# A gated cross-attention block on one core: gelu kept in PSUM, its high part copied by ScalarE, and a reordered first chunk

## The chip, the core and the metric

The kernel runs on one core of one Trainium2 chip. A core has five engines that run their own instruction streams and wait for each other by semaphores: TensorE (PE in the profile, its weight loads PEld), VectorE (DVE), ScalarE (ACT), GpSimd (POOL) and SyncE (SP), which here starts the transfers. SBUF is the on-chip memory, PSUM the accumulator memory, 8 banks of 512 float32 for each of 128 partitions. The metric is the device time of one execution in microseconds.

## What is computed

```python
def _L0_ffn_ref(h, W_fc, b_fc, A_fc, B_fc, W_proj, b_proj, A_proj, B_proj):
    h = qat_lora_linear(h, W_fc, b_fc, A_fc, B_fc)      # 256 -> 1024
    h = jax.nn.gelu(h, approximate=False)
    return qat_lora_linear(h, W_proj, b_proj, A_proj, B_proj)   # 1024 -> 256
def qat_lora_linear(x, W, b, A, B):
    Wq = fake_quant_weight(W)        # round(W / s) * s, s = max|W| / 127, clipped
    return x @ Wq.T + b + 2 * (x @ A.T) @ B.T
x = x + tanh(g_xattn) * attention(layernorm(x), ctx, ctx, mask, Wq, bq, Wk, bk, Wv, bv, Wo, bo)
x = x + tanh(g_ffn) * _L0_ffn_ref(layernorm(x), ...)
```

x is 2 x 1024 x 256 float32, the context 2 x 64 x 256; there are 16 heads of depth 16, and LoRA has rank 16.

## The kernel before

The 2048 rows of x are worked on in four chunks of 512, c = 0 to 3. Every engine's program is written out by hand; nothing is scheduled by a planner. What an engine does next is the next line of its own program, and PSUM is handed round by a fixed table: `bank_sequence` lists every use of every bank in order, `claim` on TensorE waits until the earlier use of that bank was freed (`bank_free`), `done` tells the reader that it is full (`bank_full`).

A chunk has an attention part and a feed-forward part, and the two overlap: while TensorE does the attention of chunk c, it also does the down projection of chunk c-1.

- Attention: scores of 8 units go to banks 0 to 3, four at a time. VectorE adds the mask (`mask_scores`, L683) and takes the row maxima (`row_maxima`, L689), GpSimd subtracts them (`shift`, L310), TensorE transposes (`transpose_shifted`, L1007), ScalarE takes the exponential (L431). Then come denominators (L1016) and weighted values (L1023) in two halves m, the normalisation on VectorE (L695, L697, L701) and the output projection (`project`, L1033).
- Up projection (`up`): 8 blocks f of 128 hidden columns. A block is two matmuls of the high part of the input (`up_high`, L1059), two of the low part (`up_low`, L1063) and, issued two blocks later, one for LoRA (`up_lora`, L1070), after which the bank is full. The banks of the blocks are `UP_BANKS` = 7, 4, 5, 6, 7, 4, 5, 6. The scores of the next chunk stand behind block 1 and block 4.
- Gelu and split: matmuls run in a form that keeps fewer bits, so each hidden value is kept as a high and a low part. ScalarE writes the gelu to one of four SBUF slots (`hidden`, which lie in the memory of wfc_sb, L603). GpSimd frees the bank as soon as that is done and copies the slot to `h_hi` (`hidden_high`, L328). VectorE subtracts to get `h_lo` (`hidden_low`, L728) and frees the slot (`h_split`).
- Down projection (`down`, L1079): for each tile t of 128 rows two halves of four blocks, each block with h_hi and h_lo; then a small transpose and the LoRA part (`turn_t2`, L1087, `finish_down`, L1095), and `gated_ffn` (L741) on VectorE.

In the first chunk the weights are prepared as well. VectorE takes the largest weight (L649), TensorE spreads it, VectorE makes the scale (L655 to L662), GpSimd rounds and clips in two halves (`round_weights`, L321, L323), ScalarE takes the rounding constant off (L455, L460), TensorE transposes (`transpose_wfc`, L941, `transpose_wproj`, L962) and ScalarE copies back (L471, L478). `lora_parts` on GpSimd (L297 to L304) splits the B matrices, `transpose_bfc` (L950) and `transpose_bproj` (L979) turn them.

## Time and profile before

| | us |
|---|---|
| median of 2 runs (209.90 to 210.16) | 210.03 |
| the profiled execution, its own time | 210.74 |
| its span, from first to last instruction | 208.8 |
| TensorE busy | 179.6 |
| VectorE busy | 141.7 |
| ScalarE busy | 107.3 |
| GpSimd busy | 105.7 |
| mean granted TensorE clock (1 is full speed) | 0.975 |

The span is counted from the first instruction to the last; 1.9 us of the execution's time lie around it. A timeline row gives start, length, engine, line, operation, output and input, and in brackets how long the engine stood before it and who released it. A row of the lines view groups all instructions of a line. TensorE's matmuls are pipelined, so rows of one engine can overlap.

### The profile page before, as it was taken

Reading aid. Unit: us, or ns where it says so; the run is one execution under the profiler, and the core shown is the slowest. Engines: PE = TensorE matmul, PEld = TensorE weight load, DVE = VectorE, ACT = ScalarE, POOL = GpSimd, SP = SyncE. Lnnn points to the kernel's source line nnn. Section 1 sums busy time; section 2 is a strip of 40 time slices with the busy share of each in tenths; the row PEclk is TensorE's granted clock in tenths of the full one; section 3 lists DMA queues with packets and bytes.
Section 4 is the critical chain, followed back from the end, with each engine's and each line's share of the span. In section 5 each row is a group of like instructions: output and inputs, shape, how many; then the busy total and the mean of one; then the engine's idle time right before and its main releaser. Section 6 shows DMA issues by size and latency. Waiting matters only on the chain.

```text
span 208.8 us, 3423 instructions
## 1 busy us (share of the span) xinstructions
PE 179.6 (86%) x1229; PEld 133.2 (64%) x1229; DVE 141.7 (68%) x279; ACT 107.3 (51%) x187; POOL 105.7 (51%) x142
## 2 busy tenths in 40 slices
PE   6796498769999799699997799799978986979992
PEld 3665363357677765586776656667757556857991
DVE  3649932677489977585689957765899555953724
ACT  3243229775656966735257565552475661235521
POOL 3429930664957965339169653084478700443700
PEclk9999589988999999999999999999999999999999
DMA  5998000000006000000000000000000000010002
GB/s 177 239 252 285 13 0 0 6 0 0 0 5 201 0 3 25 25 0 25 28 0 2 3 25 0 28 25 25 0 5 0 0 28 25 0 52 0 3 0 101
DMA packets 10010, 8.38 MB, mean 40 GB/s; under 512 B 3165, under 2 KB 9722, under 8 KB 9994
## 3 DMA queue, kind: packets, MB, share of 16 engines
q1 hardware_dynamic: 9538, 8.03, 12.3%
q10 hardware_dynamic: 456, 0.14, 0.4%
q8 instruction: 10, 0.16, 0.3%
q14 instruction: 6, 0.05, 0.1%
HBM read 6.07 MB, written 2.10 MB: 39 GB/s over the span
## 4 chain that ended last, share of the span: by engine, by line
PE 63%; DVE 16%; ACT 8%; issue 7%; POOL 3%; DMA 2%; DVEq 0%; POOLq 0%; ACTq 0%
PE ps L1079 9%; PE ps L1059 7%; PE ps L1033 6%; PE ps L1063 6%; PE ps L886 5%; DVE shifted L683 5%; PE ps L1007 4%; PE ps L996 4%; PE ps L1016 3%; DVE row_max L689 3%; PE ps L877 3%; PE ps L1023 3%; PE ps L1070 3%; PE ps L1047 2%; DMA x_front<-in_x 2%
## 5 line engine op out<-in xcount | busy, mean ns | idle before, releaser
L1079 PE MATMUL ps<-wprojT,h_hi 128*128 128x288 f32 x128 | 36.5, 309 | 4.3 <-POOLq L327 2.2
L728 DVE TENSOR_TENSOR h_lo<-wfc_sb,h_hi 128x512 fp32r<-128x512 f32 x32 | 32.1, 1007 | 9.7 <-POOL h_hi L328 9.7
L310 POOL TENSOR_TENSOR shifted<-shifted,row_max 128x512 f32<-128x512 f32 x32 | 34.0, 1085 | 5.5 <-DVE row_max L689 5.5
L328 POOL TENSOR_SCALAR h_hi<-wfc_sb 128x512 fp32r<-128x512 f32 x32 | 23.5, 740 | 25.3 <-ACT wfc_sb L603 25.3
L603 ACT ACTIVATE wfc_sb<-ps,bias_cols,wscale 128x512 f32<-128x512 f32 x32 | 24.3, 778 | 20.4 <-PE ps L1070 18.1
L1079 PE MATMUL ps<-wprojT,h_lo 128*128 128x288 f32 x128 | 34.7, 295 | 0.0
L1079 PEld LDWEIGHTS ps<-wprojT,h_hi 128*128 128x128 f32 x128 | 24.1, 188 | 5.9 <-POOLq L327 3.1
L1079 PEld LDWEIGHTS ps<-wprojT,h_lo 128*128 128x128 f32 x128 | 24.1, 188 | 0.1
L431 ACT ACTIVATE probsT<-ps 128x512 f32<-128x512 f32 x32 | 18.7, 596 | 10.0 <-PE ps L1007 9.7
L1007 PE MATMUL ps<-ident,shifted 128*128 128x128 f32 x128 | 19.7, 283 | 3.6 <-POOL shifted L310 2.3
L277 POOL TENSOR_TENSOR var_eps<-moments,epsilon 128x2 f32<-128x2 f32 (+1 forms) x13 | 2.6, 197 | 37.9 <-DVE moments L629 37.9
L1059 PE MATMUL ps<-x2T_hi,wfcT 128*128 128x512 f32 x64 | 20.7, 413 | 0.6 <-DVE t L723 0.6
L1007 PEld LDWEIGHTS ps<-ident,shifted 128*128 128x128 f32 x128 | 14.6, 143 | 10.2 <-POOL shifted L310 6.6
L683 DVE TENSOR_TENSOR shifted<-ps,mask_neg 128x512 f32<-128x512 f32 x32 | 20.5, 682 | 0.6 <-PE ps L996 0.5
L1033 PE MATMUL ps<-wo_sb,oT 128*128 128x256 f32 x64 | 16.8, 408 | 4.8 <-DVE oT L701 4.8
L689 DVE TENSOR_REDUCE row_max<-shifted 128x8 f32<-128x512 f32 x32 | 20.7, 677 | 0.1
L1063 PE MATMUL ps<-x2T_lo,wfcT 128*128 128x512 f32 x64 | 19.8, 400 | 0.0
L1033 PEld LDWEIGHTS ps<-wo_sb,oT 128*128 128x128 f32 x64 | 11.9, 196 | 10.2 <-DVE oT L701 7.1
L444 ACT ACTIVATE t_rows<-ps,lora_gain 128x128 f32<-128x128 f32 x16 | 5.8, 364 | 16.7 <-PE ps L1079 16.7
L1059 PEld LDWEIGHTS ps<-x2T_hi,wfcT 128*128 128x128 f32 x64 | 10.7, 188 | 5.7 <-POOLq L327 1.7
L1063 PEld LDWEIGHTS ps<-x2T_lo,wfcT 128*128 128x128 f32 x64 | 11.8, 188 | 2.9
L886 PE MATMUL ps<-xnT,wq_sb 128*128 128x512 f32 x28 | 13.4, 602 | 0.0
(142 smaller groups left out, 320.1 us busy)
## 6 DMA issues: line engine op xcount, KB each, us to landing
wfc_sb<-in_L_ffn_W_fc SPq DMA_DIRECT2D x1, 1024.0 KB, 8.8
wproj_sb<-in_L_ffn_W_proj SPq DMA_DIRECT2D x1, 1024.0 KB, 8.3
wproj_sb<-in_x SPq DMA_DIRECT2D x2, 512.0 KB, 4.0
out<-x_front SPq DMA_DIRECT2D x8, 128.0 KB, 1.7
out<-wproj_sb SPq DMA_DIRECT2D x8, 128.0 KB, 1.7
x_front<-in_x SPq DMA_DIRECT2D x2, 256.0 KB, 3.6
x_front<-in_x SPq DMA_DIRECT2D x1, 512.0 KB, 5.2
wk_sb<-in_L_xattn_Wk SPq DMA_DIRECT2D x1, 256.0 KB, 3.9
```

The lines of the kernel that those rows point to most:

```text
L310: nc.gpsimd.tensor_tensor(scores, scores, row_max[:, u].unsqueeze(2).broadcast_to([P, HH, KC]), ALU.subtract)\
L328: nc.gpsimd.tensor_scalar(h_hi[:, f], hidden[:, f % HIDDEN_SLOTS], 1.0, 0.0, ALU.mult, ALU.add)\
L603: nc.scalar.activation(hidden[:, f % HIDDEN_SLOTS], bank(key), ACT.Gelu, bias=bfc_cols[:, f:f + 1], scale=wscale[:, 0:1]).then_inc(hidden_ ...
L683: nc.vector.tensor_tensor(shifted[:, u], bank(key).rearrange("p (t j k) -> p t j k", t=T, j=2), mask_neg[:, tiles].unsqueeze(2).broadcast_ ...
L689: nc.vector.tensor_reduce(row_max[:, u], shifted[:, u].rearrange("p t j k -> p (t j) k"), AX_X, ALU.max)\
L728: nc.vector.tensor_tensor(h_lo[:, f], hidden[:, f % HIDDEN_SLOTS], h_hi[:, f].bitcast(F32), ALU.subtract).then_inc(h_split, 1)
L886: last = nc.tensor.matmul(dst, wq_sb[:, k, m * P:(m + 1) * P], xnT[:, k], start=(k == 0), stop=(k == KD - 1))
L1007: last = nc.tensor.transpose(dst[:, t * P:(t + 1) * P], shifted[:, u, t].rearrange("p j k -> p (j k)"), ident[:])
L1033: last = nc.tensor.matmul(dst[:, t % 2 * D:(t % 2 + 1) * D], oT[:, m, t * P:(t + 1) * P], wo_sb[:, m], start=(m == 0 and t % 2 == 0), stop ...
L1059: nc.tensor.matmul(dst, wfcT[:, k, f * P:(f + 1) * P], x2T_hi[:, k], start=(k == 0), stop=False)
L1063: nc.tensor.matmul(bank(("up", c, f)), wfcT[:, k, f * P:(f + 1) * P], x2T_lo[:, k], start=False, stop=False)
L1079: last = nc.tensor.matmul(dst[:, 0:DOWN], h[:, f, t * P:(t + 1) * P], wprojT[:, f], start=(f == 0 and n == 0), stop=(f == FC - 1 and n == ...
```

## The change

In the feed-forward part:

- `gelu` writes its result back into the PSUM bank. ScalarE itself then copies the bank to `h_hi`, one block behind its gelus. VectorE subtracts `h_hi` from the bank, and this increments `bank_free`. The SBUF slots, their wait `h_split` and GpSimd's copies are gone.
- GpSimd's 8 shifts of the next chunk follow in one row.
- `UP_BANKS` is as it was. The shifted transposes use banks 5 and 6 instead of 7 and 4, the down projection all four.

In the attention part two shifted transposes come earlier, the first half of the down projection of tile 2 later, and the normalisation of m = 1 stands ahead of `gated_ffn` of tile 1 on VectorE. In the first chunk W_fc is loaded and searched for its maximum in two halves, earlier; the rows of B come last among the loads; values are computed earlier; `lora_parts` on GpSimd moves behind the rounding of W_fc; the transposes of the LoRA parts move behind the exponentials; the two transposes of W_proj move into the up projection; ScalarE gates the bias row bo ahead of the first queries; TensorE issues 8 more idle matmuls at the start.

```diff
-SHIFT_BANKS = (7, 4)
-DOWN_BANKS = (5, 6)
+SHIFT_BANKS = (5, 6)
+DOWN_BANKS = (7, 4, 5, 6)
+INPUT_BANKS = (7, 4)
 UP_BANKS = (7, 4, 5, 6, 7, 4, 5, 6)
...
-            def hidden_high(c, f):
-                pool.wait_ge(hidden_ready, nth(c, FC, f))
-                pool.sem_inc(freed(("up", c, f)), 1)
-                nc.gpsimd.tensor_scalar(h_hi[:, f], hidden[:, f % HIDDEN_SLOTS], 1.0, 0.0, ALU.mult, ALU.add)\
-                    .then_inc(h_hi_ready, 1)
...
+            def gelu(c, f):
+                key = ("up", c, f)
+                wait_full(act, key)
+                nc.scalar.activation(bank(key), bank(key), ACT.Gelu, bias=bfc_cols[:, f:f + 1], scale=wscale[:, 0:1])\
+                    .then_inc(hidden_ready, 1)
+
+            def hidden_high(c, f):
+                act.wait_ge(hidden_ready, nth(c, FC, f))
+                nc.scalar.activation(h_hi[:, f], bank(("up", c, f)), ACT.Copy).then_inc(h_hi_ready, 1)
...
                 if c == 0:
+                    act.preload_act_table(ACT.Gelu)
                     unround_wproj(0)
-                for f in range(FC):
-                    key = ("up", c, f)
-                    wait_full(act, key)
-                    if c * FC + f >= HIDDEN_SLOTS:
-                        act.wait_ge(h_split, nth(c, FC, f) - HIDDEN_SLOTS)
-                    nc.scalar.activation(hidden[:, f % HIDDEN_SLOTS], bank(key), ACT.Gelu,
-                                         bias=bfc_cols[:, f:f + 1], scale=wscale[:, 0:1]).then_inc(hidden_ready, 1)
...
+                    unround_wproj(1)
+                gelu(c, 0)
+                for f in range(1, FC):
+                    gelu(c, f)
+                    hidden_high(c, f - 1)
+                    if c == 0 and f in (1, 2):
+                        read_wprojT(f - 1)
+                hidden_high(c, FC - 1)
...
             def hidden_low(c, f):
                 dve.wait_ge(h_hi_ready, nth(c, FC, f))
-                nc.vector.tensor_tensor(h_lo[:, f], hidden[:, f % HIDDEN_SLOTS], h_hi[:, f].bitcast(F32),
-                                        ALU.subtract).then_inc(h_split, 1)
+                key = ("up", c, f)
+                nc.vector.tensor_tensor(h_lo[:, f], bank(key), h_hi[:, f].bitcast(F32), ALU.subtract)\
+                    .then_inc(freed(key), 1)
...
                 t2_low(c - 1, 1)
+                normalise(c, 1)
                 gated_ffn(c - 1, 1)
-                normalise(c, 1)
...
                 transpose_wfc(0)
+                transpose_wfc(1)
+                transpose_bproj()
                 for pair in range(2):
                     project(0, 1, pair)
+                spread_wproj_max()
                 transpose_normed("xT", 0, 1, range(T))
-                transpose_wfc(1)
-                spread_wmax(1)
+                transpose_bfc(0)
+                transpose_bfc(1)
                 queries(1, 0)
```

**TensorE, up projection of the second chunk.** From the LoRA matmul behind block 3 to the one behind block 5 (in the new program L1079 is `up_high`, L1083 `up_low`, L1090 `up_lora`, L1016 the scores). Before:

```order
L1070 MATMUL ps<-t,bfcT 128x512
L1059 MATMUL ps<-x2T_hi,wfcT 128x512 [waits x2hi_ready,bank_free7]
L1059 MATMUL ps<-x2T_hi,wfcT 128x512 [waits x2hi_ready]
L1063 MATMUL ps<-x2T_lo,wfcT 128x512 x2
L1070 MATMUL ps<-t,bfcT 128x512
L996 MATMUL ps<-k_blocks,qT 128x128 [waits bank_free2,bank_free1,bank_free3,bank_free0]
L996 MATMUL ps<-k_blocks,qT 128x128 x15
L1059 MATMUL ps<-x2T_hi,wfcT 128x512 [waits x2hi_ready,bank_free4]
L1059 MATMUL ps<-x2T_hi,wfcT 128x512 [waits x2hi_ready]
```

After:

```order
L1090 MATMUL ps<-t,bfcT 128x512
L1079 MATMUL ps<-x2T_hi,wfcT 128x512 [waits x2hi_ready,bank_free7]
L1079 MATMUL ps<-x2T_hi,wfcT 128x512 [waits x2hi_ready]
L1083 MATMUL ps<-x2T_lo,wfcT 128x512 x2
L1090 MATMUL ps<-t,bfcT 128x512
L1016 MATMUL ps<-k_blocks,qT 128x128 [waits bank_free2,bank_free1,bank_free3,bank_free0]
L1016 MATMUL ps<-k_blocks,qT 128x128 x15
L1079 MATMUL ps<-x2T_hi,wfcT 128x512 [waits x2hi_ready,bank_free4]
L1079 MATMUL ps<-x2T_hi,wfcT 128x512 [waits x2hi_ready]
```

No instruction moved here; block 4 still waits for bank_free7 and block 5 for bank_free4, but other instructions now raise these.

**ScalarE, the same place.** Before, the gelus (L603):

```order
L603 ACTIVATE wfc_sb<-ps,bias_cols,wscale 128x512 [waits h_split,bank_full7]
L603 ACTIVATE wfc_sb<-ps,bias_cols,wscale 128x512 [waits h_split,bank_full4]
L603 ACTIVATE wfc_sb<-ps,bias_cols,wscale 128x512 [waits h_split,bank_full5]
L603 ACTIVATE wfc_sb<-ps,bias_cols,wscale 128x512 [waits h_split,bank_full6]
L603 ACTIVATE wfc_sb<-ps,bias_cols,wscale 128x512 [waits h_split,bank_full7]
```

After, gelu (L507, output in PSUM) and the high part (L512):

```order
L507 ACTIVATE ps<-ps,bias_cols,wscale 128x512 [waits bank_full7]
L507 ACTIVATE ps<-ps,bias_cols,wscale 128x512 [waits bank_full4]
L512 ACTIVATE h_hi<-ps 128x512 [waits hidden_ready]
L507 ACTIVATE ps<-ps,bias_cols,wscale 128x512 [waits bank_full5]
L512 ACTIVATE h_hi<-ps 128x512 [waits hidden_ready]
L507 ACTIVATE ps<-ps,bias_cols,wscale 128x512 [waits bank_full6]
L512 ACTIVATE h_hi<-ps 128x512 [waits hidden_ready]
L507 ACTIVATE ps<-ps,bias_cols,wscale 128x512 [waits bank_full7]
L512 ACTIVATE h_hi<-ps 128x512 [waits hidden_ready]
```

Each gelu but the first is now followed by the copy of the block before it.

**GpSimd, first chunk.** From the mask on. Before (L297 to L304 are `lora_parts`, L310 the shifts):

```order
L338 TENSOR_SCALAR mask_neg<-mask_neg 128x512 [waits mask_loaded]
L297 TENSOR_SCALAR bproj_parts<-bproj_lora 128x2x32 [waits lora_b_loaded]
L297 TENSOR_SCALAR bproj_parts<-bproj_lora 128x2x32
L298 TENSOR_SCALAR bfc_parts<-bfc_lora 128x32x16
L302 TENSOR_TENSOR bproj_parts<-bproj_lora,bproj_parts 128x2x32 [waits parts_high]
L302 TENSOR_TENSOR bproj_parts<-bproj_lora,bproj_parts 128x2x32
L304 TENSOR_TENSOR bfc_parts<-bfc_lora,bfc_parts 128x32x16
L310 TENSOR_TENSOR shifted<-shifted,row_max 128x512 [waits max_ready] x8
L277 TENSOR_TENSOR var_eps<-moments,epsilon 128x4 [waits moments_ready0]
L281 TENSOR_TENSOR rstd<-var_eps,minus_half 128x4 [waits var_eps_ready0]
L286 TENSOR_SCALAR minus_mean<-moments 128x4
L290 TENSOR_TENSOR mean_off<-minus_mean,rstd 128x4 [waits rstd_ready0,minus_mean_ready]
```

After (L321 adds the gated bias to x, L315 the shifts, L326 and L328 round W_fc, L302 begins `lora_parts`):

```order
L337 TENSOR_SCALAR mask_neg<-mask_neg 128x512 [waits mask_loaded]
L321 TENSOR_TENSOR x_front<-x_front,bo_gated 128x512 [waits normed_ready0,rows_gated]
L321 TENSOR_TENSOR x_front<-x_front,bo_gated 128x512
L315 TENSOR_TENSOR shifted<-shifted,row_max 128x512 [waits max_ready] x8
L326 TENSOR_SCALAR wfc_sb<-wfc_sb,wscale_inv 128x1024 [waits wscale_ready]
L328 TENSOR_SCALAR wfc_sb<-wfc_sb 128x1024 [waits wfc_rounded]
L326 TENSOR_SCALAR wfc_sb<-wfc_sb,wscale_inv 128x1024 [waits wscale_ready]
L328 TENSOR_SCALAR wfc_sb<-wfc_sb 128x1024 [waits wfc_rounded]
L282 TENSOR_TENSOR var_eps<-moments,epsilon 128x4 [waits moments_ready0]
L286 TENSOR_TENSOR rstd<-var_eps,minus_half 128x4 [waits var_eps_ready0]
L291 TENSOR_SCALAR minus_mean<-moments 128x4
L295 TENSOR_TENSOR mean_off<-minus_mean,rstd 128x4 [waits rstd_ready0,minus_mean_ready]
```

The LoRA parts moved from ahead of the shifts to behind the rounding, and the bias is added ahead of the shifts.

## Rows read from the trace of the kernel before

**Rows 1.** The page, part 1: busy us (share of span) xinstructions
```profile
PE 179.6 (86%) x1229; PEld 133.2 (64%) x1229; DVE 141.7 (68%) x279; ACT 107.3 (51%) x187; POOL 105.7 (51%) x142
```

**Rows 2.** Windows, a middle chunk: length, then busy time of each engine
```profile
97.85:141.88 44.03, 40.25 (x285) 29.85 (x285) 33.28 (x64) 23.84 (x42) 22.89 (x29) 1.00 0.04 13
```

**Rows 3.** Timeline, last chunk, TensorE: start, length, line; blocks 4 and 7
```profile
189.67 0.64 PE L1059 MATMUL ps<-x2T_hi,wfcT 128*128 128x512 f32 x2
...
193.19 0.64 PE L1059 MATMUL ps<-x2T_hi,wfcT 128*128 128x512 f32 x2
```

**Rows 4.** Timeline, up projection of the second chunk
```profile
103.15 0.78 ACT L603 ACTIVATE wfc_sb<-ps,bias_cols,wscale 128x512 f32<-128x512 f32 x1 [2.72 <-PE ps L1070]
...
104.11 0.65 PE L1059 MATMUL ps<-x2T_hi,wfcT 128*128 128x512 f32 x2
104.12 0.62 POOL L328 TENSOR_SCALAR h_hi<-wfc_sb 128x512 fp32r<-128x512 f32 x1 [4.67 <-ACT wfc_sb L603]
104.31 0.78 ACT L603 ACTIVATE wfc_sb<-ps,bias_cols,wscale 128x512 f32<-128x512 f32 x1 [0.39 <-PE ps L1070]
...
104.77 0.69 DVE L728 TENSOR_TENSOR h_lo<-wfc_sb,h_hi 128x512 fp32r<-128x512 f32 x1 [1.04 <-POOL h_hi L328]
...
106.49 0.73 PE L1059 MATMUL ps<-x2T_hi,wfcT 128*128 128x512 f32 x2
...
107.96 0.78 ACT L603 ACTIVATE wfc_sb<-ps,bias_cols,wscale 128x512 f32<-128x512 f32 x1 [1.69 <-PE ps L1070]
...
108.93 0.64 PE L1059 MATMUL ps<-x2T_hi,wfcT 128*128 128x512 f32 x2
```

**Rows 5.** Lines: xcount, busy us and mean ns of one, idle before
```profile
L728 DVE TENSOR_TENSOR h_lo<-wfc_sb,h_hi 128x512 fp32r<-128x512 f32 x32 | 32.1, 1007 | 9.7 <-POOL h_hi L328 9.7
L603 ACT ACTIVATE wfc_sb<-ps,bias_cols,wscale 128x512 f32<-128x512 f32 x32 | 24.3, 778 | 20.4 <-PE ps L1070 18.1 <-DVE h_lo L728 2.4
...
L328 POOL TENSOR_SCALAR h_hi<-wfc_sb 128x512 fp32r<-128x512 f32 x32 | 23.5, 740 | 25.3 <-ACT wfc_sb L603 25.3
...
L717 DVE TENSOR_TENSOR x2T_lo<-ps,x2T_hi 128x512 fp32r<-128x512 f32 x8 | 5.2, 687 | 1.7 <-ACT x2T_hi L588 1.7
...
L588 ACT ACTIVATE x2T_hi<-ps 128x512 fp32r<-128x512 f32 x8 | 4.3, 594 | 0.6 <-PE ps L877 0.5
```

**Rows 6.** Timeline, first chunk
```profile
15.19 0.45 POOL L297 TENSOR_SCALAR bproj_parts<-bproj_lora 128x64 fp32r<-128x64 f32 x2 [3.69 <-DMA bproj_lora<-in_L_ffn_B_proj]
...
18.08 8.05 POOL L310 TENSOR_TENSOR shifted<-shifted,row_max 128x512 f32<-128x512 f32 x8
...
24.07 1.09 PE L950 MATMUL ps<-ident,bfc_parts 128*128 128x128 f32 x4 [3.00 <-DVEq L675]
...
37.86 1.12 POOL L321 TENSOR_SCALAR wfc_sb<-wfc_sb,wscale_inv 128x1024 f32<-128x1024 f32 x1 [10.01 <-DVE wscale_inv L660]
...
42.83 2.51 POOL L316 TENSOR_TENSOR x_front<-x_front,bo_gated 128x512 f32<-128x512 f32 x2
...
53.31 1.50 PE L1059 MATMUL ps<-x2T_hi,wfcT 128*128 128x512 f32 x4
...
68.86 0.40 PE L1079 MATMUL ps<-wprojT,h_hi 128*128 128x288 f32 x1 [0.92 <-ACT wprojT L478]
```

**Rows 7.** The chain that ended last: start us, us, what
```profile
44.40 2.66 PE ps L1033 x8
...
125.36 1.00 PE ps L1016 x8
...
131.91 1.99 PE ps L1033 x8
```

**Rows 8.** Windows with the granted clock after POOL's column
```profile
17.60:21.30 3.70, 1.54 (x12) 1.06 (x10) 3.70 (x7) 1.02 (x2) 3.70 (x5) 0.99 0.81 320
...
24.07:28.10 4.03, 4.03 (x13) 3.20 (x14) 3.89 (x9) 1.20 (x2) 3.62 (x7) 0.50 0.00 0
...
173.00:177.00 4.00, 2.41 (x15) 2.04 (x14) 2.39 (x5) 0.00 (x0) 0.00 (x0) 1.00 0.09 33
```

## What the change is predicted to do

> **What bounds the kernel now.** The shares of busy time come first: TensorE works 179.6 of 208.8 us [rows 1], so no change of order can save more than the 29.2 us in which it rests. The windows by stage say where that rest lies. A middle chunk (97.85 to 141.88, from the start of one up projection to the next) has 40.25 busy of 44.03 [rows 2]. So from the second chunk on the kernel is bound by TensorE, and whatever holds TensorE goes straight into the time. VectorE and GpSimd have spare time there; the first 54 us have the rest of the idle time.
>
> The timeline of one up projection then shows how TensorE is fed. Eight blocks f of five 512-column matmuls go through only four PSUM banks, 7, 4, 5, 6, 7, 4, 5, 6. In the last chunk, where nothing lies between them, blocks 4 to 7 start at 189.67 to 193.19, one each 1.17 us [rows 3]. Block 4 needs the bank of block 0. Today that is free as soon as ScalarE's gelu has read it: gelu 0 runs 103.15 to 103.93, block 4 starts at 104.11, 0.18 later [rows 4]. The hand-over is already just in time.
>
> **The change, part by part.**
>
> *1. The bank is now freed three steps later.* The gelu stays in PSUM; ScalarE copies the high part out of the bank; VectorE takes the low part out of the bank, and only its increment frees it. ScalarE's order is gelu 0, gelu 1, high 0, gelu 2, high 1 and so on. So block f+4 waits for low f, which waits for high f, which stands behind gelu f+1 on ScalarE. Gelu f+1 needs the bias-and-LoRA matmul of f+1, and TensorE issues that at the end of block f+3. From block 4 on, every block therefore waits for a whole round trip that starts at the end of the block just before it. The order of matmuls inside the up projection is as it was, and the four banks are too.
>
> The round trip, block start to next block start: 1.47 until gelu can start (a block that begins from rest: 106.49 to 107.96 [rows 4]), gelu 0.75 (between its mean 0.78 and the pace of three in a row; in PSUM it isn't in the trace), high part 0.59 (the ScalarE copy PSUM to SBUF of x2T_hi, 594 ns), 0.03 hand-over (POOL ends at 104.74, VectorE starts at 104.77), low part 0.69 (the same subtraction from PSUM, x2T_lo, 687 ns), 0.18 to TensorE [rows 4, 5]. Sum 3.71 us against 1.17 today: 2.54 more for each block.
>
> Middle chunk: gelu 1 starts at 104.31, so block 4 starts at 104.31 + 0.75 + 0.59 + 0.03 + 0.69 + 0.18 = 106.55 instead of 104.11, +2.4. Between blocks 4 and 5 stand the scores, so that pair takes 2.38 today (104.11 to 106.49) and 3.71 then, +1.3. Blocks 5 to 7 take 2.44 today (106.49 to 108.93 [rows 4]) and 7.42 then, +5.0. Together **+8.7**.
>
> Last chunk: block 4 +2.4 as there; blocks 5, 6, 7 have no scores between them [rows 3] and add 3 x 2.54 = 7.6. Together **+10.0**, and behind it lies only TensorE's own work.
>
> What softens it afterwards: TensorE rests less between its first down half and the shifts, but the low part of block 7 comes late (ScalarE still has three gelus and four high parts when block 7's matmuls end: some 4.6 us, and the table load for the exponentials stands behind them), so next to nothing is won there. The second half of the attention wins more. From the second denominators to the second projection 6.55 us pass today (125.36 to 131.91 [rows 7]), because the gated output of tile 1 stands ahead of the normalisation on VectorE. With it behind, TensorE's own work fills about 5.1 of them: -1.5 a chunk, of which the middle ones give back 0.7 because a down half that stood ahead now follows. I take -0.8 for each middle chunk and -1.7 for the last attention. In the first chunk the two wproj transposes move into the stalls and the 0.92 us wait for their copy goes [rows 6]; with a gelu 0 that starts later behind a table load and two copies I take -1.3 for it.
>
> Sum of part 1: (8.7 - 1.3) + (8.7 - 0.8) + (8.7 - 1.7) + 10.0 = **+32.3**.
>
> *2. What leaves other engines.* GpSimd loses 32 copies (23.5 us) and VectorE's low part falls from 1007 to about 687 ns, 10.2 us in all [rows 5]. ScalarE gains 32 x 0.59 = 19 us. The first two are at nothing: both engines have idle time in each stage, TensorE's work hides it. Uncovered they would be worth at most TensorE's idle in a middle chunk, 3.8 us [rows 2].
>
> *3. The first chunk.* Today TensorE stands 3.0 us at 24.07 for a bank that VectorE frees behind all row maxima, the rounding of W_fc starts at 37.86 when the scale is there, [rows 6], and the projection's second half starts at 44.40 [rows 7]. In the changed order no transposes of LoRA parts stand among the exponentials, and the first normalisation no longer waits for them: it can come soon after the last shift (18.08 + 8.05 = 26.13). I put the scale near 30; four rounding passes, 4.97 long today (37.86 to 42.83), end near 35. Then GpSimd has the input's deviations (an estimate of 1.6) and the LoRA parts (15.19 to 18.08, 2.9 [rows 6]) ahead of the transpose that TensorE now runs before the second half of the projection: 39.5 to 40. That gives about -4.5 at 44.40, and the up projection, 8.9 later at 53.31, comes about as much earlier. Against it, ScalarE's gating of the bias row now waits for a load ahead of the first queries: up to 1 us, inside the estimate. Bounds: 0 (the new wait for the LoRA parts eats it all) and -8 (all that the scale gains, 37.86 to 30). I take **-4.5**.
>
> *4. The clock.* In the stalls TensorE works about 1.5 of each 3.7 us. The granted clock was 0.99 while TensorE was busy 1.54 of 3.70 us (17.60 to 21.30), and 0.50 (the 1.2 GHz level) in 24.07 to 28.10 behind it, although work had resumed; with 2.41 of 4.00 busy at 173 to 177 it stayed at 1.00 [rows 8]. The stalls look like the first. At the low level a block takes up to twice its 1.17, so the round trip grows by about 1.0. With two blocks at it in three chunks and three in the last: +9, and 1.5 for the down projection that begins at the low level in the tail (in the others it hides behind the low part of block 7). Bounds 0 and +18 (every stalled block and 2 us behind each). I take **+10**.
>
> Sum against the profiled execution's own 210.7: 210.7 + 32.3 - 4.5 + 10 = 248.5, and 247.8 against the median 210.03 (0.7 lower). I say 247.5.
>
> **Two sentences of the Trainium skill.** The page "ScalarE: Activation LUTs" (Step-by-step: what each stage is for) says that ScalarE reaches PSUM faster than SBUF as a destination, which would speak for the gelu in place, and limits it to kernels where TensorE can spare the PSUM. No row here has ScalarE write PSUM; were gelu 0.1 shorter for it, 16 round trips would save 1.6 us. The page "PSUM — Partial Sum Buffer" (Summary: rules for kernel authors) asks that PSUM be evacuated promptly; today's just-in-time hand-over agrees with that, and the change does the opposite.
>
> **Rivals.**
> - *The clock holds at its full level.* The stalls are short and each holds a burst of matmuls; the 173 to 177 stretch also had rests [rows 8]. Then 247.5 - 10 = 237.5.
> - *The ScalarE and VectorE steps on one bank slow each other or gelu in place is dear.* For it: nothing in the trace does this. Against: the copies from PSUM run at an even 594 ns. At twice the gelu's price 16 round trips give +12: 260.
> - *The stall is covered and the change is a gain.* It decides if block f+4 waits less than 0.3 us for its bank: then 15 of the 29.2 us of rest could go (head 4.5, 3.6 per chunk): about 196 to 203. For it: VectorE and GpSimd stop holding each other. Against: the order on TensorE and ScalarE leaves no way round, since high f can't run before gelu f+1 and that not before block f+3 is done. The stalls would have to be 0.3 instead of 2.5.
> - *Nothing to be seen*: the head gains 8 and more, and the stalls are a fourth of what I say. No row supports it.
>
> **How the numbers follow.** Clock falls: 0.66 (243 to 256). Clock holds: 0.24 (232 to 242). Dear PSUM steps: 0.06 (256 to 266). Gain: 0.02. Near no change: 0.02. The likeliest gives 247.5. Eight in ten need the first two: 234 to 257, which takes in a head between 0 and -8. By over 2% (4.2 us, about what a measurement of this kernel can tell from none): slower 0.96, same 0.02, faster 0.02.
>
> **What would show it.** In the up projection of each chunk: the first high matmul of blocks 4 to 7 idle some 2.2 us with VectorE's low part as releaser, block starts 3.7 apart or 4.7 where the clock column shows 0.5; TensorE's idle near 60 us instead of 29. Right for the head: second projection half near 40 with a wait for GpSimd just ahead. Wrong: blocks 1.2 to 2 us apart, a full clock in the stalls (10 us less), or gelu far from 0.75.

## The result, and the profile after

| | before | after |
|---|---|---|
| median, us | 210.27 (209.77 to 214.39, 10 runs) | 258.70 (256.35 to 262.58, 11 runs) |
| ratio | | 1.228, 95% interval 1.223 to 1.233 |
| span of the profiled execution | 208.8 | 257.6 (its own time 259.36) |
| mean granted TensorE clock | 0.975 | 0.854 |

A kernel's executions differ by some us with the granted clock (before: eight at 209.8 to 210.6, two at 214); medians here are of all of them, ratios leave out those over 1.5% above the kernel's fastest.

The change costs 48 us. I had said 247.5 and a range up to 257: the direction and the mechanism of the hand-over were right, the first chunk was wrong, and the sum was 11 us short and outside the range.

Part 1 of the page answers to [rows 1], and the groups of part 5 to [rows 5] (after the shapes: count, busy us and mean ns of one, idle before it and its releaser).

```profile
PE 200.8 (78%) x1238; PEld 146.6 (57%) x1238; DVE 131.8 (51%) x280; ACT 122.2 (47%) x219; POOL 82.0 (32%) x110
...
L736 DVE TENSOR_TENSOR h_lo<-ps,h_hi 128x512 fp32r<-128x512 f32 x32 | 21.9, 689 | 62.2 <-ACT h_hi L512 62.2
L507 ACT ACTIVATE ps<-ps,bias_cols,wscale 128x512 f32<-128x512 f32 x32 | 24.1, 753 | 56.7 <-PE ps L1090 56.7
L1079 PE MATMUL ps<-x2T_hi,wfcT 128*128 128x512 f32 x64 | 26.8, 514 | 27.7 <-DVE h_lo L736 25.4
L1099 PE MATMUL ps<-wprojT,h_hi 128*128 128x288 f32 x128 | 40.1, 334 | 3.9 <-DVE h_lo L736 3.9
...
L512 ACT ACTIVATE h_hi<-ps 128x512 fp32r<-128x512 f32 x32 | 18.6, 599 | 0.0
```

TensorE is busy 21 us longer with nearly the same work (9 small matmuls more), because matmuls ran at the low clock (the high matmuls of the up projection, L1079 here: 514 ns each, 413 before), and it stands 56.8 us instead of 29.2. Of that, 25.4 us are one wait: the first high matmul of a block (L1079) for VectorE's low part (L736). Gelu in place takes 753 ns, 778 to SBUF; the low part from PSUM 689 instead of 1007.

The chain of work that ended last goes through this wait. Its pieces in the second chunk's up projection (start us, us, what) answer to [rows 4]:

```profile
125.86 0.73 PE ps L1079 x2
126.60 0.47 PE ps L1083 x2
127.07 0.24 PE ps L1090
127.33 0.75 ACT ps L507
128.08 0.52 ACT h_hi L512
128.63 0.70 DVE h_lo L736
129.38 0.74 PE ps L1079 x2
...
132.89 1.22 PE ps L1079 x2
...
137.47 4.21 PE ps L1099 x16
```

A block's matmuls (three rows), its gelu, the high part of the block before, its low part, and only then the next block: a ring of 3.52 us where the kernel before starts a block each 1.17. At 137.47 the first 16 matmuls of the down projection take 4.21 us; 16 more at the full clock take 2.12 (158.87).

The last chunk on TensorE, which answers to [rows 3], and the windows of the same stretch (the number behind POOL's column is the granted clock):

```profile
226.69 0.74 PE L1079 MATMUL ps<-x2T_hi,wfcT 128*128 128x512 f32 x2 [2.08 <-DVE h_lo L736]
...
230.69 1.22 PE L1079 MATMUL ps<-x2T_hi,wfcT 128*128 128x512 f32 x2 [2.08 <-DVE h_lo L736]
...
235.28 1.22 PE L1079 MATMUL ps<-x2T_hi,wfcT 128*128 128x512 f32 x2 [2.08 <-DVE h_lo L736]
...
222.00:226.00 4.00, 2.59 (x10) 1.80 (x10) 0.06 (x1) 2.02 (x3) 0.00 (x0) 1.00 0.00 0
226.00:230.00 4.00, 1.92 (x5) 1.00 (x5) 0.69 (x2) 1.27 (x2) 0.00 (x0) 0.68 0.00 0
230.00:234.00 4.00, 2.50 (x5) 1.50 (x5) 0.64 (x1) 0.77 (x2) 0.00 (x0) 0.50 0.00 0
```

The clock is 1.00 in the window with the first stall and 0.50 (the 1.2 GHz level) from 230 on; the blocks are then 4.6 apart.

The first chunk, with rows of three engines, answers to [rows 6]:

```profile
12.85 0.51 ACT L491 ACTIVATE bo_gated<-bo_gated,gates_tanh 128x256 f32<-128x256 f32 x1 [3.07 <-DMA bo_gated<-in_L_xattn_bo]
...
13.86 1.17 PE L1016 MATMUL ps<-k_blocks,qT 32*128 32x128 f32 x32 [2.46 <-ACT qT L415]
...
31.56 1.12 POOL L326 TENSOR_SCALAR wfc_sb<-wfc_sb,wscale_inv 128x1024 f32<-128x1024 f32 x1 [4.50 <-DVE wscale_inv L667]
...
38.27 0.45 POOL L302 TENSOR_SCALAR bproj_parts<-bproj_lora 128x64 fp32r<-128x64 f32 x2
...
41.24 0.69 PE L999 MATMUL ps<-ident,bproj_parts 128*128 128x128 f32 x2 [2.93 <-POOL bfc_parts L309]
41.73 3.62 PE L1053 MATMUL ps<-wo_sb,oT 128*128 128x256 f32 x8
...
49.61 1.66 PE L970 MATMUL ps<-ident,bfc_parts 128*128 128x128 f32 x8 [2.65 <-DVE wmax_all L662]
...
56.11 1.50 PE L1079 MATMUL ps<-x2T_hi,wfcT 128*128 128x512 f32 x4
```

The scale is there at 31.5 (before 37.9), as hoped. But the second half of the projection starts at 41.73, behind a 2.93 wait for the LoRA parts, and takes 3.62 us; then TensorE stands 2.65 for the row maximum of W_proj, with whose bank the transposes of B_fc are to be written; the up projection starts at 56.11 (before 53.31).

**Where the 48.8 us of span lie.** A mark that every kernel has is the first matmul of the layer's input with A_fc in each up projection (the start of its LoRA part; L1067 here, L1047 before). Its times cut the span into a first chunk, three periods and a tail:

| us | first chunk | period 1 | period 2 | period 3 | tail |
|---|---|---|---|---|---|
| before | 54.65 | 43.97 | 44.04 | 41.91 | 24.2 |
| after | 57.45 | 56.24 | 53.90 | 51.78 | 38.2 |
| difference | +2.8 | +12.3 | +9.9 | +9.9 | +14.0 |
| predicted | -4.5 | +9.4 | +9.9 | +9.0 | +14.5 |

(The predicted row adds, from its steps: 8.7 - 1.3 + 2, 8.7 - 0.8 + 2, 8.7 - 1.7 + 2, and 10 + 3 + 1.5; the sum on record rounds the clock's 10.5 to 10.) The last three are within 1 us. The miss is 7.3 in the first chunk and 2.9 in the period behind it. The marks are of one execution of each kernel.

### The profile page after: what moved, and what is told of

Its sections match the earlier page's. It is cut to its first block, busy times and chain, and to the rows that moved or that the text cites. A ratio compares the mean times of both kernels' runs of the same rounds, so it can differ in the third digit from the quotient of the medians.

```text
span 257.6 us, 3384 instructions
## 1 busy us (share of the span) xinstructions
PE 200.8 (78%) x1238; PEld 146.6 (57%) x1238; DVE 131.8 (51%) x280; ACT 122.2 (47%) x219; POOL 82.0 (32%) x110
## 4 chain that ended last, share of the span: by engine, by line
PE 62%; ACT 13%; DVE 10%; POOL 5%; issue 5%; DMA 3%; SPq 1%; DVEq 0%; ACTq 0%
PE ps L1099 13%; PE ps L1079 10%; PE ps L1083 7%; PE ps L897 5%; DVE h_lo L736 5%; PE ps L1053 5%; ACT ps L507 5%; PE ps L1027 5%; PE ps L1090 3%; DMA bo_gated<-in_L_xattn_bo 3%; ACT h_hi L512 3%; PE ps L1036 3%; PE ps L1016 3%; PE ps L888 2%; POOL rstd L286 2%
## 5 line engine op out<-in xcount | busy, mean ns | idle before, releaser
L315 POOL TENSOR_TENSOR shifted<-shifted,row_max 128x512 f32<-128x512 f32 x32 | 32.8, 1043 | 79.3 <-DVE row_max L696 79.3
L736 DVE TENSOR_TENSOR h_lo<-ps,h_hi 128x512 fp32r<-128x512 f32 x32 | 21.9, 689 | 62.2 <-ACT h_hi L512 62.2
L507 ACT ACTIVATE ps<-ps,bias_cols,wscale 128x512 f32<-128x512 f32 x32 | 24.1, 753 | 56.7 <-PE ps L1090 56.7
L1079 PE MATMUL ps<-x2T_hi,wfcT 128*128 128x512 f32 x64 | 26.8, 514 | 27.7 <-DVE h_lo L736 25.4
L1099 PE MATMUL ps<-wprojT,h_hi 128*128 128x288 f32 x128 | 40.1, 334 | 3.9 <-DVE h_lo L736 3.9
L1099 PE MATMUL ps<-wprojT,h_lo 128*128 128x288 f32 x128 | 37.9, 317 | 0.0
L1079 PEld LDWEIGHTS ps<-x2T_hi,wfcT 128*128 128x128 f32 x64 | 12.4, 225 | 38.0 <-DVE h_lo L736 32.8
L1099 PEld LDWEIGHTS ps<-wprojT,h_hi 128*128 128x128 f32 x128 | 26.9, 210 | 6.2 <-DVE h_lo L736 3.9
L1099 PEld LDWEIGHTS ps<-wprojT,h_lo 128*128 128x128 f32 x128 | 26.8, 210 | 0.2
L1083 PE MATMUL ps<-x2T_lo,wfcT 128*128 128x512 f32 x64 | 24.5, 481 | 0.0
L512 ACT ACTIVATE h_hi<-ps 128x512 fp32r<-128x512 f32 x32 | 18.6, 599 | 0.0
L1083 PEld LDWEIGHTS ps<-x2T_lo,wfcT 128*128 128x128 f32 x64 | 14.7, 233 | 3.9
L742 DVE TENSOR_TENSOR t<-ps,t 64x128 fp32r<-64x128 f32 x16 | 4.7, 294 | 23.2 <-ACT t L447 22.9
L1090 PE MATMUL ps<-t,bfcT 128*128 128x512 f32 x32 | 15.7, 542 | 0.0
L1016 PE MATMUL ps<-k_blocks,qT 32*128 32x128 f32 x256 | 11.5, 319 | 4.9 <-ACT qT L415 2.5
```

The source lines that it names most:

```text
L315: nc.gpsimd.tensor_tensor(scores, scores, row_max[:, u].unsqueeze(2).broadcast_to([P, HH, KC]), ALU.subtract)\
L507: nc.scalar.activation(bank(key), bank(key), ACT.Gelu, bias=bfc_cols[:, f:f + 1], scale=wscale[:, 0:1])\
L512: nc.scalar.activation(h_hi[:, f], bank(("up", c, f)), ACT.Copy).then_inc(h_hi_ready, 1)
L736: nc.vector.tensor_tensor(h_lo[:, f], bank(key), h_hi[:, f].bitcast(F32), ALU.subtract)\
L1079: nc.tensor.matmul(dst, wfcT[:, k, f * P:(f + 1) * P], x2T_hi[:, k], start=(k == 0), stop=False)
L1083: nc.tensor.matmul(bank(("up", c, f)), wfcT[:, k, f * P:(f + 1) * P], x2T_lo[:, k], start=False, stop=False)
```

## The experiments

Ratios are to the kernel before, with 95% intervals. "Slots" is the hand-over of before: gelu to an SBUF slot, the bank given back right after it. The marks of all kernels, as in the table above (of the traced execution; the median is of all):

| us | median | first chunk | period 1 | period 2 | period 3 | tail |
|---|---|---|---|---|---|---|
| a_old_split | 216.55 | 54.33 | 47.67 | 44.68 | 41.91 | 24.2 |
| b_slots_scalar | 219.16 | 58.65 | 49.79 | 43.23 | 41.49 | 24.2 |
| c_high_own | 220.88 | 57.12 | 48.28 | 44.44 | 41.67 | 26.8 |
| h_before_psum | 271.20 | 57.67 | 62.08 | 57.81 | 56.67 | 37.2 |
| e_idle_last | 254.39 | 56.97 | 55.80 | 53.90 | 51.74 | 33.5 |
| d_wmax_bank3 | 257.17 | 55.41 | 57.64 | 53.91 | 51.79 | 38.2 |
| f_head | 254.48 | 51.64 | 56.01 | 54.49 | 51.70 | 38.3 |
| n_after_head | 250.74 | 50.84 | 55.77 | 53.91 | 51.77 | 38.2 |
| i_wproj_old | 259.53 | 54.83 | 58.77 | 54.55 | 51.79 | 38.3 |
| l_slots_wproj | 212.94 | 56.54 | 43.62 | 44.72 | 41.92 | 24.2 |
| g_head_slots | 207.99 | 51.70 | 43.64 | 44.67 | 41.88 | 24.2 |
| j_own_head | 213.41 | 52.11 | 47.06 | 44.46 | 41.68 | 26.9 |
| k_head_busy | 207.04 | 51.49 | 43.62 | 44.70 | 41.91 | 24.2 |
| m_lora_early | 203.06 | 47.00 | 43.64 | 43.62 | 43.23 | 24.2 |

### The hand-over

**a_old_split**: the changed kernel with the whole old hand-over.

```diff
-nc.scalar.activation(bank(key), bank(key), ACT.Gelu, ...)
+nc.scalar.activation(hidden[:, f % HIDDEN_SLOTS], bank(key), ACT.Gelu, ...)
-# ScalarE: h_hi from the bank, one block behind
+pool.sem_inc(freed(("up", c, f)), 1)
+nc.gpsimd.tensor_scalar(h_hi[:, f], hidden[:, f % HIDDEN_SLOTS], 1.0, 0.0, ALU.mult, ALU.add)
```

> The changed kernel with the old hand-over put back: gelu into an SBUF slot, the bank freed when gelu is done, the high part copied by GpSimd (interleaved with the shifts as before), the low part from SBUF. Loads, first chunk, bank tables and attention order stay as changed. Theory 1 (the loss is the bank held until the low part is taken, and the low clock that its stalls cause): blocks 1.17 us apart again, clock near full from the second chunk on, 210 us (206 to 214), made of the head's +3 and about -1 for each attention. Rival 2 (a good part of the loss sits in the new order of loads, first chunk and attention): 225 or more.

216.55 (214.51 to 216.71), 1.028 (1.021 to 1.035). So the hand-over is 42 of the 48 us; the tail is back at 24.2 and periods 2 and 3 are within 0.7 of before. What stays is slower than before and not equal to it, 2.5 above my range: 3.7 us in period 1, and a first chunk no shorter than before. In the traces its first chunk is 3.1 us shorter than the changed kernel's, though nothing that a alters runs before the mark; behind the first mark it is 41.7 us shorter.

**b_slots_scalar**: slots and the bank freed at the gelu, but the high part still by ScalarE, one block behind:

```diff
+nc.scalar.activation(hidden[:, f % HIDDEN_SLOTS], bank(key), ACT.Gelu, ...)
+pool.sem_inc(freed(("up", c, f)), 1)
-nc.scalar.activation(h_hi[:, f], bank(("up", c, f)), ACT.Copy)
+nc.scalar.activation(h_hi[:, f], hidden[:, f % HIDDEN_SLOTS], ACT.Copy)
```

**c_high_own**: everything as changed, PSUM held, but each high part directly behind its own gelu:

```diff
-gelu(c, 0)
-for f in range(1, FC):
-    gelu(c, f)
-    hidden_high(c, f - 1)
+for f in range(FC):
+    gelu(c, f)
+    hidden_high(c, f)
```

> The changed kernel with gelu into an SBUF slot and the bank freed when gelu is done, but the high part still copied by ScalarE, one block behind its gelus, now from the slot. This parts who holds the bank from who does the copies. Theory 1 (holding the bank): blocks back at about 1.2 us, 212 us (208 to 218); ScalarE's 1.3 us a block lies a little over TensorE's 1.17. Rival 1 (ScalarE's 19 us of added copies are the bound): stays above 240.

> The changed kernel with one thing moved: on ScalarE each high copy stands directly behind its own gelu instead of behind the next one. PSUM is still held until the low part. Theory 1: the round trip then spans two blocks, 3.7 us for two instead of one, so blocks from 4 on stand about 1.85 apart instead of 3.5 to 4.6; clock full; 223 us (217 to 230). Rival 1 (ScalarE's work or PSUM access as such): no change, 255 or more.

b: 219.16 (218.18 to 219.45), 1.042 (1.036 to 1.048), 1.2 above the range; ScalarE's added copies are not the bound. c: 220.88 (220.09 to 222.22), 1.052 (1.045 to 1.058). This is the clearest pair: to free the bank early (b) takes away 39.5 us, to leave the bank held and only swap two instructions on ScalarE (c) takes away 37.8. The loss needs both, the held bank and a high part that waits behind the next gelu; either one alone leaves 9 to 11 us over the kernel before, most of it in the first chunk and period 1. The second chunk of c on TensorE:

```profile
112.08 0.73 PE L1077 MATMUL ps<-x2T_hi,wfcT 128*128 128x512 f32 x2 [1.03 <-DVE h_lo L734]
...
114.54 0.73 PE L1077 MATMUL ps<-x2T_hi,wfcT 128*128 128x512 f32 x2
...
115.81 0.63 PE L1077 MATMUL ps<-x2T_hi,wfcT 128*128 128x512 f32 x2
...
118.17 0.73 PE L1077 MATMUL ps<-x2T_hi,wfcT 128*128 128x512 f32 x2 [1.03 <-DVE h_lo L734]
```

Two waits of 1.03, where the changed kernel has three of 2.08 and one of 0.38 behind the scores, and the mean clock stays at 0.957.

**h_before_psum**: the kernel before with the changed hand-over alone:

```diff
-nc.scalar.activation(hidden[:, f % HIDDEN_SLOTS], bank(key), ACT.Gelu, ...)
+nc.scalar.activation(bank(key), bank(key), ACT.Gelu, ...)
+if f: hidden_high(c, f - 1)      # ScalarE, from the bank
-nc.vector.tensor_tensor(h_lo[:, f], hidden[...], h_hi[:, f], ALU.subtract).then_inc(h_split, 1)
+nc.vector.tensor_tensor(h_lo[:, f], bank(key), h_hi[:, f], ALU.subtract).then_inc(freed(key), 1)
```

> The kernel before, with the one part alone: Gelu in place in PSUM, the high part copied by ScalarE one block behind, the low part taken from PSUM by VectorE, which gives the bank back. Orders of attention, loads and weights are those of before. Theory (the held bank is nearly the whole loss): 210.3 + 42 = 250 to 253 (246 to 257), with four starts 3.5 us apart in each chunk and the up projection of the first chunk still at 53 to 54. Rival (the held bank hurts mainly together with the new order of attention, whose shifts and down banks follow it): 225 to 240.

271.20 (267.81 to 274.00), 1.277 (1.272 to 1.282): 14 us above the range of the theory, and further from the rival. 3.0 of it lie in the first chunk, where nothing is changed up to the mark. Its trace has, at the start of the second chunk's down projection, a wait of 3.62 us where the changed kernel waits 1.23:

```profile
138.89 1.22 PE L1054 MATMUL ps<-x2T_hi,wfcT 128*128 128x512 f32 x2 [2.08 <-DVE h_lo L723]
...
145.86 0.61 PE L1074 MATMUL ps<-wprojT,h_hi 128*128 128x288 f32 x1 [3.62 <-DVE h_lo L723]
```

The down projection of before uses banks 5 and 6, the banks of blocks 6 and 7, whose low parts are the last. In the first chunk the transposes of W_proj wait for the banks of blocks 4 and 5 as well (2.17 and 1.75). The changed bank table (down projection in 7, 4, 5, 6; W_proj in 0 and 1) shortens the first and avoids the second. Beside a held bank the whole rest of the change is worth 10 us by the ratios (1.277 to 1.228; 12.5 in the medians), beside slots it costs 6 (1.028). How much of this is the banks of the down projection no run tells apart; W_proj's part is in i_wproj_old below.

### The clock

**e_idle_last**: 24 idle matmuls fill part of each of the last chunk's four stalls.

```diff
 for f in range(EARLY, FC):
+    if c == LAST and f >= 4:
+        keep_busy(24)      # matmul(ps[:, 3, 0:P], ident_bf, ident_bf)
     up_high(c, f)
```

> The changed kernel, with 24 idle TensorE matmuls (bf16 identity by identity, written to bank 3, which the last chunk does not use until its down products) put ahead of each of blocks 4 to 7 of the last up projection, where TensorE stands 2.08 us. Nothing that is computed changes. Theory (the short stalls themselves bring the clock from 1.00 to 0.50, and the low clock then lengthens the round trip from 3.5 to 4.6 us): the clock stays at 1.00 in the last chunk, the blocks start 3.5 us apart, the stretch from the last up projection to the end falls from 39.3 to about 35 us, and the time from 258.7 to 254.5 (253 to 256). Rival (the clock falls for another reason, or the low clock costs nothing because VectorE and ScalarE set the pace): no change, 258.2 to 259.5, or above it by up to 3 us because the idle matmuls at a low clock run past the stall.

254.39 (251.42 to 255.94), 1.204 (1.192 to 1.216).

```profile
223.50 1.51 PE L1148 MATMUL ps<-ident_bf 128*128 128x128 bf16 x24
225.74 0.73 PE L1079 MATMUL ps<-x2T_hi,wfcT 128*128 128x512 f32 x2 [0.72 <-DVE h_lo L736]
...
229.24 0.73 PE L1079 MATMUL ps<-x2T_hi,wfcT 128*128 128x512 f32 x2 [0.72 <-DVE h_lo L736]
...
232.75 0.73 PE L1079 MATMUL ps<-x2T_hi,wfcT 128*128 128x512 f32 x2 [0.72 <-DVE h_lo L736]
...
226.00:230.00 4.00, 3.28 (x32) 2.61 (x32) 0.69 (x1) 1.26 (x2) 0.00 (x0) 1.00 0.02 4
230.00:234.00 4.00, 3.27 (x32) 2.40 (x31) 0.69 (x1) 1.26 (x2) 0.00 (x0) 1.00 0.00 0
```

TensorE still waits for VectorE, now 0.72 behind 1.51 of idle work. The clock stays at 1.00, the blocks are 3.5 apart instead of 4.6, and the tail falls by 4.7 us, from 38.2 to 33.5. That the stalls bring the clock down, and that this costs 4.7 there, is shown.

The page "TensorE: Matmul & The Clock Gate" of the Trainium skill (A second HAM failure mode: psum-queue depth-cycling) tells of a kernel that cycles through PSUM banks, rests briefly between groups of matmuls and so goes back and forth between the two clock levels. This trace agrees: 1.00, 0.62, 1.00, 0.85, 0.50 in five windows of the second chunk's stalls.

### The first chunk

**d_wmax_bank3**: the row maximum of W_proj in another bank.

```diff
-... ("bprojT", 4), (("wmaxT", 1), 5)]
+... ("bprojT", 4), (("wmaxT", 1), 3)]
```

> The changed kernel with the spread maximum of W_proj in bank 3 instead of bank 5, so that the transposes of the LoRA parts no longer wait in TensorE's row until VectorE has read that maximum (a wait of 2.65 us at 49.6 in the changed kernel). Theory 3 (this wait and the low clock around it are what turned the expected gain of the first chunk into a loss): the up projection of the first chunk starts 3 to 4 us earlier, 254.5 us (252 to 256.5). Rival 3 (TensorE would wait elsewhere for the same chain, the input of the second layer norm): less than 1 us.

257.17 (254.82 to 258.76), 1.220 (1.211 to 1.230): -1.5 in the medians, which the intervals (1.223 to 1.233 for the changed kernel) don't tell from none, and -2.0 in the mark. The rows behind the LoRA parts say more:

```profile
43.91 3.62 PE L1053 MATMUL ps<-wo_sb,oT 128*128 128x256 f32 x8
...
54.08 1.50 PE L1079 MATMUL ps<-x2T_hi,wfcT 128*128 128x512 f32 x4
```

This execution came 2.2 us later to the projection (43.91 against 41.73), after a front with a later bias row and a lower clock. From there to the up projection it takes 10.17 us instead of 14.38: the wait for bank 5 and the low clock behind it are worth 4.2 us in this stretch, a little more than I expected.

**f_head**: that, and the second half of the output projection ahead of what waits for the LoRA parts.

```diff
 transpose_wfc(0)
+project(0, 1, 0); project(0, 1, 1)
 transpose_wfc(1)
-transpose_bproj()
-project(0, 1, 0); project(0, 1, 1)
 spread_wproj_max()
+transpose_bproj()
```

> The changed kernel, with two things undone in the order of the first chunk: the second half of the output projection stands ahead of the second transposes of W_fc and of the transposes of B_proj (it stood behind both), and the row maximum of W_proj goes to bank 3 and not to bank 5, which the transposes of B_fc need. Theory (the shorter attention of the first chunk was given back in waits behind the LoRA parts on GpSimd, 2.93 us, and behind bank 5, 2.65 us, and in the low clock around them): the up projection of the first chunk starts at 50 to 51.5 and not at 56.7, and the time falls to 252.5 (250 to 255). Rival (the loads or the weight scale set the first chunk, and these waits only take the place of others): the start moves by under 2 us, 256.5 to 259.

254.48 (253.85 to 255.37), 1.210 (1.207 to 1.214): -4.2, inside the range; the mark is 5.8 earlier, 0.6 of it already at the scale (31.01 against 31.56).

```profile
36.18 1.99 PE L1053 MATMUL ps<-wo_sb,oT 128*128 128x256 f32 x8 [1.17 <-DVE oT L708]
...
40.69 0.44 PE L999 MATMUL ps<-ident,bproj_parts 128*128 128x128 f32 x2 [1.96 <-POOL bfc_parts L309]
...
43.84 1.65 PE L970 MATMUL ps<-ident,bfc_parts 128*128 128x128 f32 x8
...
50.31 1.50 PE L1079 MATMUL ps<-x2T_hi,wfcT 128*128 128x512 f32 x4
```

The projection takes 1.99 us instead of 3.62, at the full clock, 5.5 us sooner. The wait for bank 5 is gone, the one for GpSimd's LoRA parts is 1.96 and now delays only transposes.

**n_after_head**: two moves more. GpSimd makes the LoRA parts before it rounds W_fc, in the 4.5 us in which it waits for the scale; ScalarE gates the bias row behind the first queries.

```diff
+lora_parts()
 for half in range(2):
     round_weights(0, half, ...)
 inverse_deviation(0, slice(0, T), 3); mean_offsets(1)
-lora_parts()
@@ ScalarE
-gate_row(bo_gated, 0)
 first_queries_out(0); first_queries_out(1)
+gate_row(bo_gated, 0)
```

> f_head (254.5) with the same two moves. Theory (the shorter attention is worth what I took, 4.5 us, once nothing of the weight preparation stands in the way): up projection of the first chunk at 48.5 to 49.5 (before 53.3, changed kernel 56.1, f_head 50.3), 253 (251 to 254.5). Rival (the first chunk is bound by the loads and the scale): no change against f_head, 254 to 255.

250.74 (248.01 to 252.25), 1.189 (1.182 to 1.195), 3.7 less than f_head and just below the range. The traced execution took 252.25, with the mark only 0.8 earlier than f_head's: the scores start 2.0 sooner (11.35), but the second half of the projection takes 3.25 us at a low clock instead of 1.99. With these four places set right the changed kernel's first chunk is even so 3.8 us shorter than before (50.84 against 54.65).

### W_proj in the first up projection

**l_slots_wproj** and **i_wproj_old** put the transposes of W_proj back behind blocks 6 and 7 in banks 7 and 4, its second conversion behind gelu 1, and the Gelu table into the attention: l on a_old_split, i on the changed kernel.

```diff
-order += [(("wprojT", n), n) for n in range(2)]          # between the scores
+order += [(("wprojT", 0), 7), (("wprojT", 1), 4)]        # behind them
-if c == 0 and f in (2, 3): transpose_wproj(f - 2)
+if c == 0: transpose_wproj(0)    # behind block 7; transpose_wproj(1) behind the last LoRA matmul
+if c == 0 and f == 1: unround_wproj(1)
+if c == 0 and f == 6: read_wprojT(0)
```

> a_old_split (hand-over of before) with W_proj's transposes, banks and the Gelu table of before, and nothing else. It splits the 8.5 us between a_old_split (216.5) and g_head_slots (208). Theory (the two undone things are independent; the first period falls from 47.7 to 44 us, the start of the first up projection stays at 53): 213 (211 to 215). Rival (the projection order and bank 3 are all of it): 216 to 217.5.

> The changed kernel, with one part of the reordered first up projection undone: the transposes of W_proj go to banks 7 and 4 behind the last blocks again (they were between blocks 2, 3 and 4 in banks 0 and 1), the second conversion of W_proj stands behind gelu 1, and the Gelu table is loaded in the attention. Theory (with banks held by the hand-over, this order must wait for the low parts of blocks 4 to 7, as it did in h_before_psum, so that the changed place was right here and is not what made the first period 3 us longer than I said): gelu 0 comes 2 us sooner, the W_proj part costs 5 us more at the end, 261 (258.5 to 264). Rival (the changed place is a loss of 4 us here too, as the slot kernels suggest: first period 47.7 in a_old_split, 43.6 in g_head_slots): 254.5 (253 to 256).

l: 212.94 (211.63 to 216.54), 1.012 (1.008 to 1.016); period 1 from 47.67 to 43.62, as expected, though the up projection before it started at 55.2 and not 53. i: 259.53 (259.37 to 259.92), 1.236 (1.234 to 1.238); its period 1 grows from 56.24 to 58.77. So beside slots the new place of W_proj costs 4 us, beside held banks it gains 2.5. In the changed kernel it still has a price, which these rows show:

```profile
67.17 0.75 ACT L507 ACTIVATE ps<-ps,bias_cols,wscale 128x512 f32<-128x512 f32 x1 [1.35 <-PE ps L1090]
...
68.33 1.02 ACT L475 ACTIVATE wprojT<-ps 128x1024 fp32r<-128x1024 bf16 x1
...
69.56 1.37 PE L1016 MATMUL ps<-k_blocks,qT 32*128 32x128 f32 x32 [2.42 <-issue]
70.86 1.22 PE L1079 MATMUL ps<-x2T_hi,wfcT 128*128 128x512 f32 x2
```

The copy of W_proj that frees bank 1 stands on ScalarE behind gelu 2 (68.33), the second half of the scores waits for it 2.42 us on TensorE (the profile calls it "issue"; it starts 0.2 after that copy ends), and from 70.86 on the clock is low for three blocks, not two. This reading of the 2.9 us that period 1 is over the forecast comes from the rows; no run takes the price away and keeps the banks held.

### Versions

**g_head_slots** is a_old_split with f_head and the old W_proj; **k_head_busy** adds 16 idle matmuls in each of the two stalls ahead of the projection's second half; **m_lora_early** adds to that the two moves of n_after_head; **j_own_head** is the same idea with gelu kept in PSUM: c_high_own, f_head's order and the old W_proj.

```diff
+keep_busy(16)      # matmul(ps[:, 4, 0:P], ident_bf, ident_bf), in k and m
 transpose_wfc(0)
+keep_busy(16)
 project(0, 1, 0); project(0, 1, 1)
```

> The changed kernel with the hand-over of before (Gelu to a slot in SBUF, bank given back at once, high part on GpSimd, as in a_old_split), with the two things of f_head, and with the transposes of W_proj, their banks (7 and 4) and the Gelu table where the kernel before had them. Theory: the first chunk's up projection starts at 47 to 49 (a_old_split 53, before 53.3), the first period is back near 44 to 45 us (a_old_split 47.7), and the rest stands as in a_old_split: 216.5 - 5 - 3 = 208.5 (205 to 212), at or a little under the kernel before. Rival (the new order of the attention costs time itself in every chunk): 213 to 217.

> g_head_slots with 16 idle TensorE matmuls (bf16 identity by identity, bank 4, free there) in each of the two stalls of 1.3 and 1.2 us of the first chunk, ahead of the transposes of W_fc and of the second half of the output projection. Nothing that is computed changes. Theory (the clock of 0.5 from 36 to 46 us comes from these stalls): the projection's second half takes 2.0 and not 3.45 us, the up projection starts 2 us sooner, 205.5 (203 to 207). Rival (the clock falls behind the attention whatever TensorE does in the stalls): 207.5 to 209.

> k_head_busy (205.7 at best, median 207.0) with two more moves in the first chunk: GpSimd makes the LoRA parts before it rounds W_fc, in the 4.5 us in which it waits for the scale, and ScalarE gates the output-projection bias row behind the first queries, not ahead of them. Theory (these two places hold the rest of the first chunk): the scores start at 12.6 and not 13.2, the transposes of B_proj do not wait (1.96 us), the up projection starts at 48 to 49 and not 50.2, 205 (203 to 206.5). Rival (the B loads land too late for the early place, and the rounding then stands behind them): start at 50 to 52, 207 to 209.

> The changed kernel with Gelu in place in PSUM kept, but three orders altered: the high part directly behind its own Gelu (c_high_own), the output projection and the row maximum of W_proj as in f_head, and W_proj as in i_wproj_old. Theory (nearly all that is left of the loss in c_high_own, 220.9, is the first chunk and its up projection; the held bank alone costs 2 to 3 us in the tail): 220.9 - 5 - 2.5 = 213.5 (210 to 217). Rival (the held bank costs every chunk): 217 to 221.

g: 207.99 (204.49 to 208.91; no ratio, the four lie too far apart), inside its range, though the up projection starts at 50.4 and not at 47 to 49. k: 207.04 (205.71 to 207.78), 0.985 (0.982 to 0.989), at the upper end of the range and just outside: the projection's second half is down to 1.99 us, but the clock falls behind it instead (0.69 in 42 to 46) and nothing is won at the mark. j: 213.41 (212.93 to 213.94), 1.015 (1.012 to 1.018), as expected; gelu in PSUM can be had for 5 to 6 us over slots (against g), by the marks 2.7 of them in the tail and 3.4 in period 1, and it is not faster than the kernel before. m: **203.06** (200.88 to 203.96), 0.964 (0.959 to 0.968), 3.6% under the kernel before, at the lower end of the range; its up projection starts 2.3 us sooner than the theory said.

```profile
31.48 1.06 PE L1180 MATMUL ps<-ident_bf 128*128 128x128 bf16 x16
...
33.45 1.06 PE L1180 MATMUL ps<-ident_bf 128*128 128x128 bf16 x16
34.79 1.99 PE L1064 MATMUL ps<-wo_sb,oT 128*128 128x256 f32 x8 [0.28 <-DVE oT L720]
...
37.17 0.38 PE L1010 MATMUL ps<-ident,bproj_parts 128*128 128x128 f32 x2
...
41.72 1.91 PE L908 MATMUL ps<-xnT,wq_sb 128*128 128x512 f32 x4
...
45.66 1.50 PE L1090 MATMUL ps<-x2T_hi,wfcT 128*128 128x512 f32 x4
...
34.00:38.00 4.00, 3.28 (x29) 2.57 (x25) 3.96 (x5) 2.71 (x3) 2.12 (x5) 1.00 0.00 0
38.00:42.00 4.00, 2.75 (x17) 1.97 (x18) 3.46 (x14) 3.58 (x9) 1.89 (x4) 1.00 0.01 2
42.00:46.00 4.00, 4.00 (x17) 2.16 (x15) 1.81 (x8) 2.77 (x6) 3.05 (x3) 1.00 0.00 0
```

The transposes of B_proj (37.17) don't wait any more, the clock is 1.00 in every window, and the up projection starts at 45.66. n_after_head has nearly the same order without the idle matmuls (it loads the Gelu table later, its scores start 0.3 later) and starts it at 49.50 with clocks of 0.74, 0.83 and 0.60 in the same windows. This speaks for up to 3.5 us from the clock once the waits are short; it compares one execution of each, and k against g, the pair that differs in the idle matmuls alone, shows 0.2.

## Why the prediction was right in kind and short in size

1. *The bank is freed three steps later, +32.3, with the clock +42.3.* The mechanism is right. The round trip is 3.52 us where I said 3.71, and 4.58 at the low clock where I said 4.7; gelu, high part and low part are in the chain within 0.07 us of the sizes taken from the rows of before, and TensorE starts 0.05 behind the low part, not 0.18. The reason that I gave ("high f can't run before gelu f+1 and that not before block f+3 is done") is the one that b and c isolate.
   That the sum came out is in part luck. Changed kernel against a_old_split, the hand-over alone, is 258.7 - 216.55 = 42.2. But my 42.3 holds give-backs of 3.8 from the attention and W_proj, which a has too; for the hand-over alone I had 8.7 x 3 + 10 + 10 = 46. So it was cheaper than I said: 9.2 us in period 2 and 9.9 in period 3, against 8.7 and 2 for the clock. And the give-backs of 0.8 and 1.7 are not there: beside slots the new attention's periods are 44.68 and 41.91, before 44.04 and 41.91, although the stretch from the second denominators to the second projection did shrink, from 6.55 to 5.04 us (151.23 to 156.27). The two errors nearly cancel in periods 2 and 3.
   Not seen was that this sum needs the changed bank table. On the kernel before my steps would give about 210.3 + 46 = 256; h measured 271. That the down projection's banks also moved out of the way of the last low parts I never priced.
2. *What leaves GpSimd and VectorE is worth nothing.* Right within what the runs can tell: with slots (a, g) both have that work back, and periods 2 and 3 are as short as before. With the copies on ScalarE (b) the two are 1.9 us shorter together than a's, which is no more than executions differ: period 3 is 43.23 in m and 41.88 in g, with the same program there.
3. *First chunk -4.5.* **This step failed**: +2.8, a miss of 7.3 (over the five kernels with this order of work the mark lies between 0.3 before and 4.0 behind that of the kernel before, never 4.5 before it). The parts up to the projection were read nearly rightly: the scale came at 31.5 (I said near 30), the LoRA parts at 41.2 (39.5 to 40). What was wrong is the sentence "the up projection, 8.9 later at 53.31, comes about as much earlier". The 8.9 us behind it were not a fixed length. In the changed order the projection took 3.62 us at the low clock (2.66 before), and behind it came a wait of 2.65 us that I had not looked for: the transposes of B_fc need bank 5, where the row maximum of W_proj lies, and VectorE reads that behind the layernorm. The transposes themselves (1.66) now stand here too, and the first queries behind them took 3.02 us at a low clock (1.95 before). So 14.4 us lie between 41.73 and 56.11; with the row maximum in another bank (d) they are 10.2. My bound of 0, "the new wait for the LoRA parts eats it all", was no bound; the front part added 1.3 us for the load of the bias row. f (-4.2 us, clear of the noise) and n show that these places are the cause: with them set right the same attention gives -3.0 and -3.8 at the mark against before.
4. *The W_proj part of step 1, -1.3 and two blocks at the low clock.* Mis-sized: period 1 grew by 12.3, not 9.4. The sign of the move was right beside held banks (i: 2.5), but the scores wait for ScalarE's copy and three blocks run low.
5. *The clock, +10.* Right where it was tested: 3 + 1.5 predicted for the tail, 4.7 measured (e). In the middle chunks, where I had hidden the slow start of the down projection, it takes 4.21 instead of 2.12 us; how much of it is hidden was not separated.

The rival "the clock holds" (237.5) is refuted by the windows, "PSUM steps are dear" by 753 ns, and the gain and "nothing to be seen" by the 48 us. The Trainium skill's sentence on the page "ScalarE: Activation LUTs" (Step-by-step: what each stage is for), that ScalarE reaches PSUM faster than SBUF, agrees with the trace, at 753 against 778 ns: 0.4 us over 16 round trips, against 42 lost for the bank.

The range ended at 257, because its upper case was priced with the first chunk between 0 and -8. The first chunk, with the same order of work, varied from 54.3 to 58.7 at its mark over five kernels (a, b, c, e and the changed one), with the landing of a load and with the clock; I had given such a spread no room.

## What to carry to other kernels

When a buffer is handed round a ring of engines, write the ring down with the position of each instruction in its engine's program: here a bank that was held through one copy behind the next block's gelu turned a pace of 1.2 us a block into 3.5 for sixteen blocks, and moving that copy ahead of the gelu took back 38 of 42 us without giving up the PSUM buffer. Price every bank of a changed table against its last reader in both directions, since the same move (the transposes of W_proj) cost 4.0 us beside one hand-over and gained 2.5 beside the other. And when a stage is shortened, follow the next stage wait by wait; "it comes as much earlier" holds only if nothing behind it waits for a third engine.

## What the runs showed of the hardware

- The granted clock fell from 1.00 to 0.50 in the last chunk where TensorE rested 2.08 us between blocks of 1.4 us (at the full clock), and stayed at 1.00 with 1.5 us of idle matmuls in each rest (e).
- The clock differed between executions of the same instructions: the second half of the projection took 3.62, 3.11 and 3.21 us in the changed kernel, a_old_split and i_wproj_old.
- VectorE's subtraction takes 1007 ns on average from SBUF and 689 from PSUM, but alone the two are alike. In a_old_split, from SBUF, it takes 0.69 us five times in the last chunk, where GpSimd has only its copies, and 1.52 (110.56) where 0.98 us of a GpSimd shift fall into it. In c_high_own, with one input in PSUM, it takes 0.69 with 0.60 us of a shift in it (112.61). The page "GPSIMD Engine Reference" of the Trainium skill (8. Key points) says that GpSimd shares its SBUF interfaces with VectorE and that they contend when a VectorE instruction has two SBUF inputs; these traces agree for the shifts, 679 ns at the least and 1527 at the most in a_old_split.
